# Two attention phases: the loop over the batches written out on all five engines

## What was changed

In the attention phase each `Fori` over the batches becomes a Python loop, so that 15 copies of its body are in the program. The batch number is then a plain integer: semaphore counts and DRAM addresses are constants. The bodies, their order and the loops of the token phases stay.

```diff
--- before.py
+++ after.py
@@ -1120,7 +1120,7 @@
                         sp.dma_start(k_ops[g][at:at + 2, :, :].rearrange("r j t -> r (j t)"),
                                      const["shift"][:, 0:KP * T]).then_inc(shift_ready, 16)
                 place_max(0, 0)
-                with sp.Fori(0, BATCH - 1) as b:
+                for b in range(BATCH - 1):
                     batch_row(b, False)
                 batch_row(BATCH - 1, True)
                 for k in range(2):
@@ -1182,7 +1182,7 @@
                 hide_later_keys(0, 0, range(NB // 2))
                 split_maxima(0, 1)
                 hide_later_keys(0, 0, range(NB // 2, NB))
-                with pool.Fori(0, BATCH - 1) as b:
+                for b in range(BATCH - 1):
                     for g in range(1, NG):
                         window(b, g, False)
                     window(b + 1, 0, False)
@@ -1264,12 +1264,10 @@
                 pe.wait_ge(shift_ready, 16 * 2 * NG)
                 pe.wait_ge(ones_ready, NG)
                 window(0, 0, None)
-                nc.disable_value_cache = True
-                with pe.Fori(0, BATCH - 1) as b:
+                for b in range(BATCH - 1):
                     for g in range(1, NG):
                         window(b, g, (b, g - 1), False)
                     window(b + 1, 0, (b, NG - 1), False)
-                nc.disable_value_cache = False
                 for g in range(1, NG):
                     window(BATCH - 1, g, (BATCH - 1, g - 1), True)
                 for p in range(NP):
@@ -1312,7 +1310,7 @@
                                                  ACT.Exp, scale=unscale[G * g + j]).then_inc(probs_ready, 1)
 
                 window(0, 0, None)
-                with act.Fori(0, BATCH - 1) as b:
+                for b in range(BATCH - 1):
                     for g in range(1, NG):
                         window(b, g, (b, g - 1))
                     window(b + 1, 0, (b, NG - 1))
@@ -1367,7 +1365,7 @@
                 turn_maxima(0, 0)
                 for g in range(1, NG):
                     maxima(0, g, (0, g - 1) if g > 1 else None)
-                with dve.Fori(0, BATCH - 1) as b:
+                for b in range(BATCH - 1):
                     for g in range(NG):
                         maxima(b + 1, g, (b + (g > 0), (g - 1) % NG))
                 join_maxima(BATCH - 1, NG - 1)
```

## What the kernel has to compute

```python
x = x + attn_a(layernorm(x))   # causal, 16 heads of 16, own k and v for each head
x = x + ffn(layernorm(x))      # int4-quantised 256x256 weight + bias + rank-16 LoRA
x = x + attn_b(layernorm(x))   # not causal, rope, 4 q heads share one k/v head, scores / sqrt(256)
x = x + ffn(layernorm(x))

def attn_a(x):                 # attn_b alike, without the mask
    q, k, v = split(x @ W_qkv.T)                  # (16 batches, 16 heads, 1024, 16)
    s = where(causal, -inf, q @ k.T * scale)      # 1024 x 1024 for each head
    return (softmax(s) @ v) @ W_out.T
```

## The kernel as it stood

| | before |
|---|---|
| median of three runs | 5719.3 us |
| profiled execution | 5715.48 us, span 5712.9 us |
| executed instructions | 150,395 |
| TensorE matmul busy | 5020.1 us (88%) |
| VectorE busy | 4775.9 us (84%) |
| ScalarE busy | 4198.3 us (73%) |
| GpSimd busy | 1230.7 us (22%) |
| instruction queues | 7.19 MB and 3.06 MB |
| mean granted clock of TensorE | 0.942 |

### Profiler output for the unedited kernel

One profiled execution on the slowest core, in us unless ns is written; L12 is line 12 of the kernel. 1 busy time (PEld: TensorE's weight loads), 2 busy tenths in 40 slices (PEclk: granted clock), 3 DMA queues, 4 the chain that ended last, 5 costly groups with the idle time before them and its releaser, 6 DMA issues. The chain is left out here.

```text
span 5712.9 us, 150395 instructions
## 1 busy us (share of the span) xinstructions
PE 5020.1 (88%) x45612; PEld 1954.2 (34%) x45644; DVE 4775.9 (84%) x9029; ACT 4198.3 (73%) x8039; POOL 1230.7 (22%) x2879
## 2 busy tenths in 40 slices
PE   7988888888888886888699999999999999999687
PEld 4652222222222223666322222222222222222366
DVE  5549888888888883999899999999999999998255
ACT  3436777777777775555389999999999999999423
POOL 0003333333333333666400000000000000000244
PEclk8998999999989998999799999999999999999889
DMA  4552212211212214555201111111111101100465
GB/s 153 185 170 57 59 59 64 64 58 58 60 57 61 67 51 124 169 171 171 77 27 31 32 35 32 31 35 36 31 32 35 36 27 35 36 28 25 124 194 175
DMA packets 376860, 424.63 MB, mean 74 GB/s; under 512 B 113456, under 2 KB 274768, under 8 KB 376048
## 3 DMA queue, kind: packets, MB, share of 16 engines
q1 hardware_dynamic: 376048, 414.38, 24.2%
HBM read 233.73 MB, written 178.26 MB: 72 GB/s over the span
## 5 line engine op out<-in xcount | busy, mean ns | idle before, releaser
L1362 DVE TENSOR_REDUCE b_bank_max<-b_scores 128x2 f32<-128x1024 f32 x2048 | 2338.5, 1214 | 122.2 <-PE b_scores L1202 121.0
L1310 ACT ACTIVATE b_probs<-b_scores_t 128x512 f32<-128x512 f32 x4096 | 2227.1, 597 | 240.8 <-PE b_scores_t L1215 197.9
L1310 ACT ACTIVATE a_probs<-a_scores_t 128x512 f32<-128x512 f32 (+1 forms) x2560 | 1283.6, 555 | 447.3 <-PE a_scores_t L1215 428.4
L1233 PE MATMUL b_out_acc<-b_probs,b_v_ones 128*32 128x256 f32 x16384 | 1339.9, 396 | 74.5 <-ACT b_out_tile L1293 55.1
L1356 DVE CUSTOM_DVE_ANT_0 a_added<-a_scores,hide 128x128 bf16<-128x128 f32 (+3 forms) x2048 | 912.1, 487 | 227.7 <-PE a_scores L1202 187.3
L1215 PE MATMUL b_scores_t<-b_q_ops,b_k_ops 50*128 50x512 f16 x4096 | 809.8, 392 | 55.3 <-issue 41.4
L1202 PE MATMUL b_scores<-b_k_ops,b_q_ops 48*128 48x512 f16 x4096 | 802.9, 389 | 44.5 <-DVE b_bank_max L1362 26.1
L1233 PE MATMUL a_out_acc<-a_probs,a_v_ones 128*32 128x256 f32 (+1 forms) x10240 | 801.8, 387 | 16.5 <-ACT a_probs L1310 5.0
L1151 POOL TENSOR_SCALAR_AFFINE_SELECT a_probs<-a_probs 128x128 f32<-128x128 f32 x2048 | 552.8, 292 | 737.0 <-ACT a_probs L1310 726.3
L1202 PE MATMUL a_scores<-a_k_ops,a_q_ops 48*128 48x512 f16 (+3 forms) x3072 | 542.6, 351 | 177.5 <-DVE a_bank_max L1362 51.4
L1362 DVE TENSOR_REDUCE a_bank_max<-a_scores 128x2 f32<-128x1024 f32 x512 | 624.7, 1220 | 18.0 <-PE a_scores L1202 9.5
(11 more groups left out here) (141 smaller groups left out, 4247.0 us busy)
## 6 DMA issues: line engine op xcount, KB each, us to landing
t_x_tile<-in_x SPq DMA_DIRECT2D x64, 512.0 KB, 4.4
attended_a<-a_out_tile SPq DMA_DIRECT2D x64, 512.0 KB, 3.4
attended_b<-b_out_tile SPq DMA_DIRECT2D x64, 512.0 KB, 2.7
a_q_ops<-q_parts_a SPq DMA_DIRECT2D x384, 64.0 KB, 2.4
a_k_ops<-k_parts_a SPq DMA_DIRECT2D x384, 64.0 KB, 2.5
b_q_ops<-q_parts_b SPq DMA_DIRECT2D x384, 64.0 KB, 2.1
q_parts_a<-t_part SPq DMA_DIRECT2D x128, 128.0 KB, 3.3
k_parts_a<-t_part SPq DMA_DIRECT2D x128, 128.0 KB, 2.3
```

Of the source, the lines that this page charges most:

```text
L1233: mm = nc.tensor.matmul(out_acc[32 * j:32 * j + 32, to:to + queries], v_ones[g][:, i, j % KH, :], probs[(g * NB + n) % NB_BUF][:, j, at:at ...
L1310: nc.scalar.activation(probs[(g * NB + n) % NB_BUF][:, j, 0:WIDTH[n]], scores_t[(G * NB * g + x) % ST][:, 0:WIDTH[n]], ACT.Exp, scale=unsc ...
L1362: ins = nc.vector.tensor_reduce(dst, bank[:, :, 0:hi - lo], AX.X, ALU.max)
```

## Forecast, written ahead of the run

The prediction took VectorE to bound the second attention and its idle time at jumps to be lost in both: 15 × 6.1 = 92 us plus 15 × 7.6 = 114 us, 5719 − 206 = 5513 us, lowered to 5505 us, range 5430 to 5590 us.

## On the chip

Change in run time: -4.0%.

The changed kernel takes 5488.47 us in the median of four runs (5485.73 to 5492.34) against 5715.77 us (5708.34 to 5738.64) for the kernel before on the same chip: a ratio of 0.9596, with a 95% interval from 0.9568 to 0.9625, or 227 us less. The profiled execution has a span of 5484.0 us.

What follows compares the result with a forecast made beforehand.

Steps and rivals of the forecast that it cites:

- The price of a jump: Second attention (b), loop's jump back: VectorE loses 3.77 and 2.37 us of two stretches, 6.1 us per batch, times 15 = 92 us.
- The sum for attention a: First attention: 2.42 and 3.15 us at TensorE's jump plus 2.07 us at VectorE's, 7.6 us per batch, 15 × 7.6 = 114 us.
- VectorE's own jump: First attention, at 1280 us: VectorE loses 2.07 us, taken for its own loop's jump.
- waits become constants, I give that nothing, as written-out and looped code run alike: Both attentions: constant waits drop register work, but this was given no saving, from VectorE's 5.00 of 5 us busy.
- Streaming the longer code: Attention loops: sixteen times longer code stalls engines twice per batch at one jump's price each, 5925 us; slower by over 0.5%: 0.03.
- loop bodies are fetched anew in every turn: Instruction queues: 10.25 MB for 150,395 executed instructions, 68 bytes each, so little new fetching was expected from writing out.

## Review

### Why the prediction was right in its outcome and wrong in two of its steps

The kernel became 227 us faster where 214 us were forecast (5505 us, measured 5488.47 us, inside the range). The main cause is the one named: the jumps back of the batch loops, TensorE's above all. With TensorE alone written out and the other four engines still looping, 176 of the 227 us appeared; with the other four written out and TensorE looping, the kernel took 5746.79 us and was 0.5% slower than before. With five turns of three batches instead of fifteen of one, and all the register arithmetic kept, 135 us appeared, so it is the jumps and not the arithmetic that carry most of it. The trace agrees: TensorE's branch takes 3.3 to 4.1 us in each of its 28 jumps, with a fetch of instructions inside, and 0.08 us where it does not jump.

**The price of a jump.** For attention b the prediction took 6.1 us, the time that VectorE was not busy in two stretches of 5 us, times 15. The step was right in kind and too small in size: with a jump the groups took 44.3 us on average of the 14, against 36.5 us without, 7.8 us each. The stretches just before and just behind, which it left out, hold another 0.8 us (4.53 and 4.63 of 5 us busy; length, then PE, PEld, DVE, ACT and POOL busy, clock, DMA share, GB/s):

```profile
3670.00:3675.00 5.00, 3.54 (x40) 1.03 (x36) 4.53 (x5) 3.81 (x8) 0.00 (x0) 1.00 0.08 20
...
3685.00:3690.00 5.00, 4.54 (x55) 1.28 (x48) 4.63 (x5) 4.76 (x11) 0.29 (x1) 1.00 0.25 105
```

TensorE idles for about 3 us, starts, idles again (1.1 to 2.3 us with its jumps alone), and works in between and behind at half of its full clock, the lower of its two levels. With TensorE alone looping a jump costs 8.1 us in b. A 3.3 us gap made without a jump cost 5.2 us, so nearly 2 us of the price come with the low clock; with ScalarE alone looping, groups with the same jump took 40.0 us where the clock fell and 38.2 us where it did not, 1.8 us for the clock. Fifteen turns have only 14 jumps back; the profile says so itself, in rows of 14 waits.

**The sum for attention a was too small**: 114 us forecast, 155 us measured, 11.1 us per jump. The term that was mis-sized is TensorE's jump, 2.42 + 3.15 = 5.6 us in the prediction: the 14 groups that hold it took 32.8 us on average against 24.7 us written out, 8.1 us more. The one batch that was read has the shortest such group of all, 31.4 us; the longest three have 35.7 us. VectorE's own jump was picked out rightly at 2.07 us: the next group took 26.9 us, 2.2 us more than written out, and with VectorE alone looping its jumps cost 35 us, 14 times 2.5 us. The fourth group of a batch, 25.4 against 24.7 us, was not counted at all. Counts in registers can slow attention a too, which the prediction put at nothing: away from the jumps its groups took 25.2 us with TensorE alone looping, 25.3 us with turns of three batches, and 24.5 us with TensorE alone written out, so it is TensorE's form (the registers together with `disable_value_cache`, which always went with them here). In the kernel before it shows little, as the one group that no jump reaches took 24.9 us. The jumps of different engines do not add up: TensorE's loop alone cost 151 us in a, VectorE's 35 us, ScalarE's 18 us, together 204 us where all of them in one kernel cost 155 us.

**The step "waits become constants, I give that nothing, as written-out and looped code run alike" was wrong.** The row that it rested on, VectorE busy for 5.00 of 5 us at 5120 us, was taken for the written-out last batch, but it lies inside the loops: TensorE and ScalarE leave their last turn at 5212 us (TensorE's last branch starts at 5212.4 us) and VectorE at 5269 us. In attention b the groups between jumps went from 36.5 to 37.0 us. The ledger of b is then 14 × 7.8 = 109 us saved, less about 0.5 us × 60 = 30 us given back, 79 us; 79.7 us were measured where 92 us were forecast. With ScalarE alone looping the groups take 36.4 us, with VectorE alone looping 37.0 us, so the form of ScalarE's instruction stream sets this. Why its longer stream, with arithmetic before each wait, lets the groups run faster was not found. The two misses, 41 us too little in a and 12 us too much in b, partly cancel, and in b a price that was too low cancels against pace that was given back. The rest of the program, put at no change, took 6 us longer. That the total came within 17 us of the forecast is luck in part.

**Streaming the longer code**, the rival with 5925 us, did not happen. In both attentions written out no engine of VectorE, ScalarE and TensorE has a gap over 1 us behind the first group, and the granted clock is 1.00 throughout. The instruction queues moved less than before, 7.44 instead of 10.25 MB. The prediction took from the 10.25 MB that loop bodies are fetched anew in every turn: for TensorE the trace bears this out, with a fetch behind each of its 28 jumps; VectorE in attention b jumps without one.

The Trainium skill, "Runtime: NRT & Kernel Launch", section "Instruction fetch mechanics", says that instructions are prefetched in sequence in blocks of 256, that most engines hold 512 and TensorE 2048, and that "a taken branch whose target isn't in the current 2-page window forces a DMA fetch of the target page before execution can continue". The traces agree. A fetch starts behind every branch of TensorE that jumps, and its turns have 2310 executed instructions in attention a and 3414 in b. Its packets have 16384 bytes, in the written-out attention b one for 257 of its executed instructions; those of the other engines have 8192 bytes. VectorE's turn has 459 in attention a, where its jump left it idle for 1.7 to 1.9 us with a fetch 1.0 us behind each branch that jumps, and 267 in b, where there was no fetch and no gap. ScalarE's turns of 375 and 591 instructions both stalled, for 1.7 to 2.7 us; that a turn under 512 can stall is shown by the 375 and the 459. The page's remark that kernels prefer full unrolling agrees too, with the 227 us.

### What to carry to other kernels

Count jumps in the profile before pricing them: three of TensorE's rows of waits for "issue" had just the 14 waits of 15 turns, and its branch instructions lasted 3.3 to 4.1 us. Such rows can miss a jump: with ScalarE alone looping only 10 of its 28 jumps ended by "issue", and VectorE's row had 15 waits. The price of a jump is the whole longer group, gap, second stall and the time at the low clock, averaged over all turns, as one turn can be the cheapest (31.4 against 32.8 us here). Here TensorE's loop was the one to write out first; an engine whose turn is short may keep its loop for nothing (VectorE, 267 instructions, 0 us in b). Before arguing from a stretch that it is straight code, find where each engine's loop ends, and expect a group's pace to move by a per cent or two either way when counts turn from registers into constants.

### What the runs showed that was not expected

Writing out four of five engines made the kernel 35 us slower (5746.79 against 5711.53 us). With its counts in registers ScalarE lets a group run 0.6 us faster, of 37.0 us, in attention b and 0.2 us, of 24.7 us, in attention a, against which stand 14 jumps of 2.7 us in b. The same form on TensorE costs some 0.5 us per group in a. TensorE shows two stalls per jump, each beside a fetch, where VectorE shows one. The clock fell behind much shorter gaps too: with ScalarE alone looping, TensorE's longest gap at a jump in b was 1.5 to 1.9 us, and in seven of 14 cases the granted clock went to half; the gaps in the other seven were as long. And 3.3 us of idle TensorE, made of nothing but semaphore increments, was enough to send the granted clock to half.
